# A delta-rule attention layer and a two-layer feed-forward block: four engines' lists of pieces laid out in another order

## What was changed

The bodies of the four functions `step`, for TensorE, VectorE, ScalarE and GpSimd in turn, hold the same calls in another order. No piece, operation or wait is altered.

```diff
--- before.py
+++ after.py
@@ -1338,27 +1338,27 @@
         def step(mlp, att, frt):
             do(att, scores, 0)
             do(mlp, out_project)
+            do(att, scores, 1)
+            do(mlp, shift_down)
             do(frt, xT_turn)
-            do(mlp, shift_down)
-            do(att, scores, 1)
+            do(att, probs_turn, 0)
             do(mlp, shift_back)
             do(frt, project, 0)
-            do(att, probs_turn, 0)
             do(frt, project, 1)
             do(mlp, z_turn)
             do(att, probs_turn, 1)
+            do(mlp, hidden, 0, 0)
             do(mlp, hidden, 0, 1)
-            do(mlp, hidden, 0, 0)
-            do(att, probs_turn, 2)
             do(frt, project, 2)
-            do(att, attend, 0)
             do(mlp, hidden, 1, 0)
             do(mlp, hidden, 1, 1)
-            do(att, probs_turn, 3)
             do(frt, qk_turn, 0)
+            do(att, probs_turn, 2)
             do(mlp, down, 0)
             do(mlp, down, 1)
             do(frt, qk_turn, 1)
+            do(att, probs_turn, 3)
+            do(att, attend, 0)
             do(att, attend, 1)
 
         layers(pe, step)
@@ -1503,28 +1503,28 @@
             do(att, row_max, 0)
             do(att, row_max, 1)
             do(mlp, residual)
+            do(att, shares, 0)
             do(mlp, stats)
-            do(att, shares, 0)
             do(mlp, stats_shifted)
             do(att, row_max, 2)
+            do(att, probs_out, 0)
+            do(mlp, normed)
             do(att, shares, 1)
-            do(mlp, normed)
-            do(att, probs_out, 0)
             do(frt, norm_sum, 0)
             do(frt, by_cos, 0)
+            do(att, probs_out, 1)
             do(frt, by_sin, 0)
-            do(att, row_max, 3)
-            do(att, probs_out, 1)
             do(att, shares, 2)
-            do(att, shares, 3)
             do(frt, norm_sum, 1)
             do(frt, by_cos, 1)
+            do(frt, by_sin, 1)
+            do(mlp, gated, 0)
+            do(att, row_max, 3)
             do(att, probs_out, 2)
-            do(mlp, gated, 0)
-            do(frt, by_sin, 1)
+            do(mlp, gated, 1)
+            do(att, shares, 3)
+            do(mlp, finish)
             do(att, probs_out, 3)
-            do(mlp, gated, 1)
-            do(mlp, finish)
 
         layers(dve, step)
 
@@ -1613,17 +1613,17 @@
 
         def step(mlp, att, frt):
             do(att, exponents, 0)
+            do(mlp, yT_out)
             do(frt, xT_out)
-            do(mlp, yT_out)
             do(att, exponents, 1)
             do(frt, squares, 0)
             do(mlp, zT_out)
             do(frt, squares, 1)
             do(att, exponents, 2)
+            do(mlp, gelu, 0)
+            do(mlp, gelu, 1)
             do(att, exponents, 3)
-            do(mlp, gelu, 0)
             do(frt, v_out)
-            do(mlp, gelu, 1)
             do(frt, qT_out)
             do(frt, kT_out)
             do(att, oT_out)
@@ -1739,16 +1739,16 @@
         def step(mlp, att, frt):
             do(frt, carry_x)
             do(frt, rows_in)
+            do(att, carry_k)
             do(mlp, rstd_of)
             do(frt, tables_in)
+            do(frt, roots, 0)
             do(frt, rot_sum, 0)
-            do(frt, roots, 0)
             do(frt, scaled, 0)
-            do(frt, roots, 1)
             do(mlp, carry_y)
             do(frt, rot_sum, 1)
+            do(frt, roots, 1)
             do(frt, scaled, 1)
-            do(att, carry_k)
             do(att, carry_v)
             if mlp and mlp[0] == DEPTH - 1:
                 last_norm(*mlp)
```

## The program it belongs to

```python
def _layer(x, wqkv, qs, ksc, wo, lg, lb, w1, b1, w2, b2):
    h = shift_token(x)
    q, k, v = jnp.split(h @ wqkv, 3, axis=-1)      # 8 heads of 64
    ...
    q = l2norm(q) * qs
    k = l2norm(k) * ksc
    q, k = rotary_xpos(q, k)
    o = local_attention(q, k, v)                   # windows of 128, with the window before
    ...
    x = x + o @ wo
    h = shift_token(x)
    h = (h - mu) / jnp.sqrt(var + 1e-05) * lg + lb
    a, g = jnp.split(h @ w1 + b1, 2, axis=-1)
    h = a * jax.nn.gelu(g, approximate=False)
    return x + h @ w2 + b2

for l in range(2):
    x = _layer(x, ...)
x = _layernorm(x_norm + x)
```

## Where the time went without the edit

| | us |
|---|---|
| median of 3 runs | 2452.28 (2448.37 to 2452.88) |
| the profiled execution | 2447.05 |
| its span | 2445.3 |
| TensorE (PE) busy | 2191.9 (90%) |
| VectorE (DVE) busy | 1690.1 (69%) |
| GpSimd (POOL) busy | 1260.9 (52%) |
| ScalarE (ACT) busy | 1224.6 (50%) |

### One profiled run, no edit

One profiled execution on the slowest core, in us unless ns is written; L12 is line 12 of the kernel. 1 busy time (PEld: TensorE's weight loads), 2 busy tenths in 40 slices (PEclk: granted clock), 3 DMA queues, 4 the chain that ended last, 5 costly groups with the idle time before them and its releaser, 6 DMA issues.

```text
span 2445.3 us, 51805 instructions
## 1 busy us (share of the span) xinstructions
PE 2191.9 (90%) x15089; PEld 1740.3 (71%) x15089; DVE 1690.1 (69%) x5026; ACT 1224.6 (50%) x3278; POOL 1260.9 (52%) x1802
## 2 busy tenths in 40 slices
PE   4888888888878569999999999999999999999997
PEld 4787787778777447777777777777767777776765
DVE  3688888887786126676766667676777767677774
ACT  3555555555553015555555555555555555555553
POOL 1545645655654144544545454554656565565653
PEclk9899999999999569999999999999999999999999
DMA  3000000000000410000000000000000000000000
GB/s 95 1 6 5 10 5 5 9 5 5 7 8 5 154 36 1 1 0 0 0 0 0 0 0 0 0 0 5 10 13 9 13 9 13 13 9 13 9 13 9
DMA packets 28454, 30.40 MB, mean 12 GB/s; under 512 B 5353, under 2 KB 27207, under 8 KB 28359
## 3 DMA queue, kind: packets, MB, share of 16 engines
q1 hardware_dynamic: 26632, 28.88, 3.6%
q10 hardware_dynamic: 1728, 0.26, 0.1%
HBM read 20.75 MB, written 8.39 MB: 12 GB/s over the span
## 4 chain that ended last, share of the span: by engine, by line
PE 56%; issue 3%; POOL 2%; DVE 1%; POOLq 0%; DVEq 0%; ACT 0%
PE f_H L1322 13%; PE f_H L1334 7%; PE f_F L1228 7%; PE f_F L1229 7%; PE f_O L1280 5%; PE f_T L1264 5%; PE f_S L1253 4%; PE f_H L1289 3%; PE f_F L1238 2%; PE f_H L1325 1%; POOL f_rstd L1727 1%; PE f_H L1302 1%; DVE f_x L1439 1%; PE f_H L1296 1%; PE f_H L1309 1%
## 5 line engine op out<-in xcount | busy, mean ns | idle before, releaser
L1322 PE MATMUL f_H<-f_zT,r_w 128*128 128x128 f32 x2560 | 331.7, 283 | 2.5 <-ACT f_gel L1607 1.2
L1322 PEld LDWEIGHTS f_H<-f_zT,r_w 128*128 128x128 f32 x2560 | 302.2, 193 | 25.1 <-issue 10.6
L1667 POOL TENSOR_TENSOR f_rot<-f_rc,f_rs 128x512 f32<-128x512 f32 x128 | 163.0, 1274 | 224.9 <-DVE f_rs L1399 222.0
L1579 ACT ACTIVATE f_E<-f_masked,f_nmax 128x256 f32<-128x256 f32 x512 | 255.4, 503 | 40.8 <-DVE f_nmax L1412 39.4
L1412 DVE CUSTOM_DVE_ANT_0 f_masked<-r_mask,f_S 128x256 f32<-128x256 f32 x512 | 189.3, 416 | 124.5 <-PE f_S L1253 121.7
L1432 DVE COPY f_ET<-f_T 128x512 f32<-128x512 f32 x256 | 174.9, 683 | 75.2 <-PE f_T L1264 75.1
L1661 POOL TENSOR_TENSOR f_rn<-f_rf,r_nhalf 128x8 f32<-128x8 f32 x128 | 213.9, 1671 | 10.7
L1228 PE MATMUL f_F<-r_wqkv,f_xT 128*128 128x512 f32 x384 | 200.0, 603 | 0.7 <-ACT f_xT L1540 0.5
L1229 PE MATMUL f_F<-r_wqkv,f_xT 128*128 128x512 f32 x384 | 198.3, 598 | 0.0
L1425 DVE TENSOR_SCALAR f_E<-f_E,f_rsum 128x256 f32<-128x256 f32 x512 | 189.5, 412 | 9.1
L1334 PE MATMUL f_H<-r_w,r_uT 128*128 128x256 f32 x768 | 176.5, 379 | 0.7 <-ACT f_gel L1611 0.5
(11 more groups left out here) (231 smaller groups left out, 5387.9 us busy)
## 6 DMA issues: line engine op xcount, KB each, us to landing
x_norm<-r_X SPq DMA_DIRECT2D x32, 128.0 KB, 1.7
f_xn<-x_norm SPq DMA_DIRECT2D x32, 128.0 KB, 2.0
out_dram<-f_y SPq DMA_DIRECT2D x32, 128.0 KB, 1.7
r_X<-in_x_dram SPq DMA_DIRECT2D x2, 1792.0 KB, 11.4
r_wqkv<-in_wqkv_dram SPq DMA_DIRECT2D x1, 3072.0 KB
r_w<-in_w_dram SPq DMA_DIRECT2D x2, 1364.0 KB, 11.6
r_rope<-in_rope_dram SPq DMA_DIRECT2D x1, 2048.0 KB
r_w<-in_w_dram SPq DMA_DIRECT2D x2, 640.0 KB
```

Of the source, the lines that this page charges most:

```text
L1322: mm = pe.matmul(bank[:, i * W:(i + 1) * W], w1[:, l, k, cols], zT[:, k, :], start=(k == 0), stop=(k == 1))
L1579: e = act.activation(E[g % 2][:, j, :], masked[g % 2][:, j, :], ACT.Exp, scale=-1.0, bias=nmax[:, h:h + 1], accum_out=psum_e[:, h:h + 1])
```

## Expected

TensorE was taken to set the pace of the feed-forward steps. From 2452 us, 19 us were taken off for layer one and 10 us added for layer two: 2443 us predicted, range 2408 to 2470.

## Timing with the edit

Slower: a run takes 1.2% more time than it did.

The changed kernel takes 2479.22 us (median of 4 runs, 2478.95 to 2482.99) against 2450.51 us before (also a median of 4); the ratio is 1.0119, with a 95% interval of 1.0106 to 1.0131. It is slower, by 28.7 us.

A forecast was written before the change was run, and what follows sets the result against it.

The forecast's parts named there:

- The old hole would be filled: TensorE, both layers: scores' second half fills waits of 0.69 us a step (layer one) and about 0.8 (layer two).
- the two waits: TensorE's waits for the residual (layer one, 22 us) and the next rows (layer two, about 26 us); both should go.
- The durations of VectorE's pieces would stay as they were: VectorE, both layers: unstated assumption that each piece keeps its old length, with no term for a longer one.
- A gain of 19 us: First layer: 22 us from the filled hole, less 3 us for the table load and probs 1.
- finish ahead of probs_out 3 in the second layer: VectorE, layer two: finish, 1.69 us, delays the copy attend 1 needs; new TensorE wait of 0.8 to 1.1 us a step.
- The forecast of 10 us lost in the second layer: Layer two: the new wait eats the filled hole's gain and costs about 0.3 us a step more, +10 us.
- The table load ahead of v_out: ScalarE: the 1.28 us load now precedes v_out, which frees qk_turn 1's bank; 3 us off layer one, with probs 1.
- one other small wait: First layer: the wait for probs 1, sharing the 3 us taken off with the table load.
- The strongest way to slower: Exponents 3, behind the table load, delay v_out and last probabilities turn; layer one gains nothing, two loses 0.6 us a step: 2471 us.

## Review

### Why the prediction was wrong

The main cause of the slowdown is an overlap that the new lists make in each of the 64 steps. VectorE's `shares` 2, two scalings of the attention weights, now stands right behind `by_sin` 0, and so runs beside GpSimd's sum `rot_sum` 0. There the two scalings take 1.65 us in place of 0.62, `gated` 0 (the first half of the gate-and-value product) comes 0.9 us later, and TensorE waits for it. With only that overlap taken away, by one wait on GpSimd, the changed kernel took 2421.9 us in place of 2479.2, 1.1% less than the kernel before.

- **The old hole would be filled: right.** The prediction said that the second half of the scores fills TensorE's waits for the next rows and for the residual, 0.7 to 0.8 us a step. Both waits are gone from the trace. With the overlap and two smaller holes closed, the new order ran in 2389.2 us, 60.7 us below the kernel before: the gain was real and was lost in other places. It is more than the 48 us at which the prediction put the two waits; where the rest comes from was not followed.
- **The durations of VectorE's pieces would stay as they were: wrong, and this is the step that failed.** It was not said, it was assumed: every piece was carried into the new order at the length it had in the old, `shares` 2 at 0.62 us, and the sum has no term for a longer one. A gain of 19 us was forecast for the first layer; instead its step grew from 23.75 to 23.94 us, 6 us in all. With the overlap taken away it was 23.07 us, a gain of 22 us. The old trace held a warning: the pair of scalings beside GpSimd's `tables_in` took 1.1 us there, and the line's mean of 412 ns hid it. In that kernel it was harmless: with that overlap taken out of it, the time stayed the same (ratio 1.0004).
- **finish ahead of probs_out 3 in the second layer: right in kind, its loss too large.** On VectorE the four operations of `finish` now delay the copy that the last `attend` needs. A wait of 0.8 to 1.1 us a step was forecast and up to 0.53 is seen. Putting the copy first gave back 18.4 us, about 0.6 us a step. The forecast of 10 us lost in the second layer, net of the filled hole, was too gloomy for this mechanism: with the overlap taken away, a step of the second layer took 23.66 us against 23.83 before, a gain of 5 us. The measured loss of 21 us there has the overlap in it.
- **The table load ahead of v_out: right in kind, sized too small.** The prediction took off 3 us in the first layer for ScalarE's table load, which now stands ahead of `v_out`, and for one other small wait. With `v_out` put back ahead of the load, 8.9 us came back, all of it in the first layer.
- **The strongest way to slower came close to the time, for another reason.** It had the table load and `exponents` 3 hold `v_out` and the last turn (transpose) of the probabilities, to 2471 us. The 8.9 us that `v_out` gave back are a sixth of what the overlap cost.
- **Another order behind the overlap gave back little.** With `gated` 0 moved ahead of `by_sin` 1 and the overlap kept, the kernel took 2473.2 us; TensorE's wait went from `gated` 0 to the turn of k, 0.5 us a step. That order also put `shares` 3 beside another operation of GpSimd, 1.30 us in place of 0.62, so it doesn't show what the order alone would give.

One thing was not tested. GpSimd's new list also puts `roots` 0 ahead of `rot_sum` 0, and in the step shown the sum starts at 1320.32 us, when `roots` 0 is done. The second sum of that step follows its `by_sin` by 0.08 us; by that delay `rot_sum` 0 would start at about 1320.1 us without `roots` 0 ahead of it, by estimate, when the first scaling starts too. The two would most likely still meet, but no run shows it.

The Trainium skill has the rule that was left out. Its page "SBUF — State Buffer", section "SBUF: two separate sides", says that VectorE and GpSimd share one pair of ports, that an operation of VectorE which uses both of its ports needs that pair, and that whichever engine starts first holds it for a whole instruction while "the other fully blocks". The page "VectorE: DVE Perf Modes", section "Mode 2×_2P — use both read ports for one tensor", puts a float32 `tensor_scalar` from SBUF to SBUF among such operations. The trace agrees: the second scaling starts 0.1 us behind GpSimd's sum and ends 0.15 us behind its end, the longest one, 1367 ns, is about one undisturbed scaling of 353 ns behind most of GpSimd's 1.29 us, and the wait that keeps the two apart brings the longest down to 379 ns. In one place it does not: scalings beside GpSimd's `roots`, 1.67 us on 128x8, keep their length (last section).

```profile
1320.32 1.29 POOL L1667 TENSOR_TENSOR f_rot<-f_rc,f_rs 128x512 f32<-128x512 f32 x1
...
1320.41 1.35 DVE L1425 TENSOR_SCALAR f_E<-f_E,f_rsum 128x256 f32<-128x256 f32 x1
```

### What to carry to other kernels

An order of pieces changes more than who waits for whom: it also decides which operations of two engines run side by side, so mark, before an order is moved, the operations whose longest time is well above their median, and see what ran next to them. Where a scaling from SBUF to SBUF would run beside a wide operation of GpSimd, let GpSimd wait for the short one, as the run at 2421.9 us did, or put a piece that reads PSUM in its place, as the old list had it. And a stretched operation is worth mending only where the engine behind it sets the pace: about 1 us more a step cost 57 us in one order, and about 0.5 us more a step cost nothing in the other.

### What the runs showed of the hardware

In these traces VectorE's scalings from SBUF to SBUF were stretched when they started behind a GpSimd operation on 256 or 512 columns, and the pieces that read PSUM were not. In the changed kernel, from the timeline around 1316 us:

```profile
1315.70 0.72 POOL L1652 TENSOR_TENSOR f_tab<-r_rope,r_scales 128x256 f32<-128x256 f32 x1
...
1315.94 0.57 DVE L1463 TENSOR_SCALAR f_z<-f_x,f_mv,f_rstd 128x128 f32<-128x128 f32 x1
```

This is the half of `normed` that goes from SBUF to SBUF, beside `tables_in`. From 1000 to 2400 us it took (min, median, max in ns), in the changed kernel and in the kernel before, where it ran behind `tables_in`:

```profile
L1463 DVE TENSOR_SCALAR f_z<-f_x,f_mv,f_rstd x58: 569/575/581, 1004.3 to 2385.2; 128x128 f32<-128x128 f32 x58
```

```profile
L1463 DVE TENSOR_SCALAR f_z<-f_x,f_mv,f_rstd x58: 333/334/336, 1021.5 to 2380.8; 128x128 f32<-128x128 f32 x58
```

The half that reads PSUM (L1464) shows the other case in the kernel before with `tables_in` made to wait for `shares` 1 (2451.0 us). There it and the copy behind it run beside `tables_in`:

```profile
1308.23 0.40 DVE L1464 TENSOR_SCALAR f_z<-f_H,f_mv,f_rstd 128x128 f32<-128x128 f32 x1
1308.33 0.73 POOL L1653 TENSOR_TENSOR f_tab<-r_rope,r_scales 128x256 f32<-128x256 f32 x1 [0.68 <-DVE f_E L1425]
1308.55 0.67 DVE L1432 COPY f_ET<-f_T 128x512 f32<-128x512 f32 x1
```

The 0.40 us are what it also took behind `tables_in` in the other two kernels. `gated` 0, which reads PSUM and SBUF, took 1.11 us with the second `rot_sum` beside it (at 1323.54 us in the changed kernel) and 1.11 us with hardly anything of GpSimd beside it (at 1319.91 us with `gated` 0 moved ahead of `by_sin` 1, the run of 2473.2 us). GpSimd's own sums took 1.26 to 1.30 us whether they overlapped a scaling or not: in these overlaps nearly all of the loss is VectorE's.

Not every operation of GpSimd stretches a scaling. In the kernel before, `shares` 3 runs beside `roots`, which works on 128x8 and takes 1.67 us, and keeps its 0.62 us; of the 127 scalings that ran beside it there, none took over 355 ns. Spans on GpSimd are rough, so when in its 1.67 us `roots` reads or writes SBUF is not shown.

```profile
1312.29 1.67 POOL L1661 TENSOR_TENSOR f_rn<-f_rf,r_nhalf 128x8 f32<-128x8 f32 x1
...
1312.47 0.62 DVE L1425 TENSOR_SCALAR f_E<-f_E,f_rsum 128x256 f32<-128x256 f32 x2
```
